# Decoder layer with routed experts, one core: GpSimd's constants for the cross attention written in other slots of the block pipeline

**Profile.** One profiled execution on the slowest core, in us unless ns is written; L12 is line 12 of the kernel. 1 busy time (PEld: TensorE's weight loads), 2 busy tenths in 40 slices (PEclk: granted clock), 3 DMA queues, 4 the chain that ended last, 5 costly groups with the idle time before them and its releaser, 6 DMA issues.

```text
span 901.1 us, 17207 instructions
## 1 busy us (share of the span) xinstructions
PE 817.0 (91%) x5453; PEld 539.0 (60%) x5453; DVE 695.9 (77%) x2188; ACT 543.5 (60%) x1398; POOL 558.4 (62%) x621
## 2 busy tenths in 40 slices
PE   5799999998689999999889999999989989989994
PEld 2344444444466666666556666666657656789772
DVE  4788888886688888889777858875886786475797
ACT  3678877885479999998554535434542545454331
POOL 4888888887641333333566748554768868763673
PEclk9899999999779999999999999999999999999997
DMA  8300000000033111000222212221223127354221
GB/s 237 108 1 0 1 1 0 1 1 0 1 101 88 54 54 43 2 2 7 60 66 59 62 34 63 56 54 40 51 64 89 44 59 208 107 176 141 57 61 48
DMA packets 57850, 51.87 MB, mean 58 GB/s; under 512 B 11587, under 2 KB 43043, under 8 KB 57763
## 3 DMA queue, kind: packets, MB, share of 16 engines
q1 hardware_dynamic: 55394, 46.05, 18.6%
q0 software_dynamic: 2304, 4.72, 1.8%
q10 hardware_dynamic: 64, 0.02, 0.0%
HBM read 21.66 MB, written 12.32 MB: 38 GB/s over the span
## 4 chain that ended last, share of the span: by engine, by line
PE 50%; DVE 20%; ACT 12%; POOL 9%; issue 7%; ACTq 0%; POOLq 0%; DVEq 0%
PE psum L1963 6%; PE psum L2105 4%; DVE area L1400 4%; ACT area L1074 4%; PE psum L1930 3%; PE psum L2179 3%; PE psum L1992 3%; PE psum L2293 3%; POOL area L837 3%; PE psum L2257 3%; PE psum L2276 3%; PE psum L2313 3%; PE psum L1970 2%; PE psum L1826 2%; PE psum L1947 2%
## 5 line engine op out<-in xcount | busy, mean ns | idle before, releaser
L928 POOL TENSOR_TENSOR area<-area,rinv 128x512 f32<-128x512 f32 x64 | 94.0, 1469 | 82.8 <-DVE rinv L1726 82.1
L1400 DVE SCALAR_TENSOR_TENSOR area<-psum,ccol,cs 128x512 f32<-128x512 f32 x128 | 89.9, 744 | 41.4 <-PE psum L1963 41.4
L1223 ACT ACTIVATE area<-psum,negmax 128x128 f32<-128x128 f32 (+1 forms) x256 | 103.6, 422 | 17.2 <-DVE negmax L1419 17.0
L1074 ACT ACTIVATE area<-area,negmax 128x256 f32<-128x256 f32 x256 | 109.3, 513 | 0.2
L1412 DVE CUSTOM_DVE_ANT_0 area<-psum,area 128x256 f32<-128x256 f32 x256 | 93.2, 420 | 13.9 <-PE psum L1915 13.4
L1211 ACT ACTIVATE area<-psum 128x512 f32<-128x512 f32 x32 | 19.1, 597 | 128.3 <-PE psum L2313 128.3
L1963 PE MATMUL psum<-area,qkw 128*128 128x512 f32 x128 | 72.9, 651 | 11.8 <-DVE area L1406 4.1
L1930 PE MATMUL psum<-ident,area 128*128 128x128 f32 x512 | 70.6, 278 | 9.8 <-DVE area L1449 7.3
L1419 DVE TENSOR_REDUCE negmax<-psum 128x2 f32<-128x512 f32 (+1 forms) x128 | 64.9, 548 | 4.7 <-PE psum L1992 4.7
L1930 PEld LDWEIGHTS psum<-ident,area 128*128 128x128 f32 x512 | 56.7, 142 | 19.1 <-issue 12.5
L2105 PE MATMUL psum<-area 128*128 128x512 f32 x128 | 63.6, 601 | 1.0
(11 more groups left out here) (303 smaller groups left out, 2097.3 us busy)
## 6 DMA issues: line engine op xcount, KB each, us to landing
area<-area SPq DMA_DIRECT2D x256, 64.0 KB
slot_out<-area SPq DMA_DIRECT2D x17, 256.0 KB, 2.3
area<-slot_in SPq DMA_DIRECT2D x8, 512.0 KB, 4.0
slot_in<-gate SPq DMA_DIRECT2D x5, 768.0 KB, 4.7
area<-in_L_ffn_re_w SPq DMA_DIRECT2D x14, 256.0 KB
area<-in_mask_BxSxS_ik SPq DMA_DIRECT2D x8, 256.0 KB, 3.7
area<-in_L_attn_W SPq DMA_DIRECT2D x5, 256.0 KB, 6.1
area<-in_x SPq DMA_DIRECT2D x4, 256.0 KB, 3.4
```

What stands on the lines that cost most here:

```text
L928: pool.tensor_tensor(p4, p4, rinv[:, u % 4, 0:4].unsqueeze(2).to_broadcast([128, 4, w]), ALU.mult)\
L1074: last = act.activation(P[:, n % 4, r, mm, :], P[:, n % 4, r, mm, :], ACT.Exp, bias=negmax[:, n % 4, r, mm:mm + 1], scale=-1.0)
L1223: last = act.activation(Pc[:, u % 4, r, mm, 0:w], psum[:, 2 * (u % 2) + r, mm * w:(mm + 1) * w], ACT.Exp, bias=negmax[:, u % 4, r, mm:mm + 1],
L1400: last = nc.vector.scalar_tensor_tensor(rp[:, w, j, :].rearrange("p (b n) -> p b n", b=2), bank[7].rearrange("p (b n) -> p b n", b=2), cco ...
```

**Old kernel.**

| | before |
|---|---|
| median of 3 | 903.59 us (902.9 to 905.5) |
| profiled execution, time and span | 902.9 us, span 901.1 us |
| PE busy | 817.0 us (91%) |
| DVE busy | 695.9 us (77%) |
| ACT busy | 543.5 us (60%) |
| POOL busy | 558.4 us (62%) |

**Reference program.**

```python
for i in range(4):                        # first stage: 4 blocks, linear attention and feed-forward
    residual = x
    q = x @ Wq[i] + bq[i]; k = x @ Wk[i] + bk[i]; v = x @ Wv[i] + bv[i]
    Q = elu(q) + 1.0; K = elu(k) + 1.0
    KV = einsum('nsh,nsh->nh', K, v); Ksum = sum(K, axis=1)
    V = Q * KV[:, None, :] * (1.0 / (Q * Ksum[:, None, :] + 1e-06))
    a = gelu(gelu(V @ Wo[i] + bo[i]))
    x = ln(a + residual)
    x = ln(gelu(gelu(x @ W1[i] + b1[i]) @ W2[i] + b2[i]) + x)
x = layernorm(x0 + x)
x = layernorm(x + cross_attention(x, ctx_1024, mask, 16 heads))    # second stage
x = layernorm(x + self_attention_and_31_experts_top_3(x))          # third stage
```

**Modification.** The 16 placing copies leave their table. `ones_column` runs at the end of slot 2, after the last operation of that slot, and two placing copies run at the end of each of slots 3 to 10. Nothing else differs.

```diff
-        PLACING_AFTER = {(1, "e1"): (0,), (1, "sum1"): (1, 2, 3, 4), (2, "em"): (5, 6), (2, "e1"): (7, 8), (2, "sum1"): (9, 10, 11, 12),
-                         (4, "sum2"): (13,), (5, "sum2"): (14,), (6, "sum2"): (15,)}
...
-                    if (s, what) == (1, "e1"):
-                        ones_column()
-                    for i in PLACING_AFTER.get((s, what), ()):
-                        placing(i)
                     for c in POOL_AHEAD.get((s, what), ()):
                         context_step(c)
+                if s == 2:
+                    ones_column()
+                if 3 <= s < 11:
+                    placing(2 * s - 6)
+                    placing(2 * s - 5)
```

**Effect.** Slower: a run takes 0.6% more time than it did.

The change took 909.1 us (median of 6, 908.63 to 911.22) against 903.69 us (median of 6) before: ratio 1.006, 95% interval [1.0046, 1.0074], so 5.4 us slower. The profiled execution took 908.73 us, its span is 907.0 us. Timed a second time on another occasion, it took 909.1 us again against 905.26 us: ratio 1.0039, [1.0024, 1.0055].

What follows compares the result with a forecast made beforehand. After about 30 us of loads and pipeline filling, a 12.78 us loop with GpSimd on its chain of waits bounds the kernel; 903.6 + 1.6 (memsets) + 2.4 (copies) = 907.6, said as 907.4 us, range 904.6 to 909.4.

Steps and rivals of the forecast that it cites:

- its sum: Whole kernel: 903.6 + 1.6 + 2.4 = 907.6 us, said as 907.4 us because some may be absorbed.
- The memset term: End of slot 2: memsets before an em idle only 0.23 us make it 1.75 us later; 1.6 us reach the chain.
- The copy term: End of slots 3 to 10: a 1.03 us pair before an em idle 0.70 us, about 0.3 us eight times, 2.4 us.
- the other outcome that the prediction named: Loop: jitter mostly swallows the second copy; with the memset paid for, 903.8 us; chance of within 0.3% 0.26.
- Slots 1 and 2: Thirteen copies and two memsets leave; the chain there runs through VectorE and TensorE without GpSimd, so no gain counted.
- the prediction's way to the other side: Slot 2: earlier sum1 lets transposes start some 2 us sooner, paying for the memset; 903.8 us; chance of within 0.3% 0.26.
- Single copies: Slots 4 to 6: the single copies had fitted into em's idle time, so removing them gives nothing back.

**Why the prediction was right.**

**The forecast** was 907.4 us, 3.8 us slower than 903.6 us; measured were 5.4 us at first and 3.8 us in the second comparison. The measured 909.1 us lies in its range of 904.6 to 909.4 us, near the top. That the second difference is just the 3.8 us of the forecast is in part luck: the forecast took 0.2 us off its sum for work that might be absorbed, and none was; and it started from 903.6 us, where the kernel before took 905.2 and 905.3 us in the later comparisons.

**Main cause.** In the block pipeline the first GpSimd operations of a slot (em, e1, root2 and sum1) stand on the chain of waits, and em, the first, had little idle time in front of it. The change put GpSimd work there that is longer than the idle time. With the memsets alone at the end of slot 2, em of slot 3 started at 45.82 us instead of 44.13, and the kernel took 906.94 us against 905.17. With the pairs of copies alone in front of em, a turn of the loop took 13.05 us instead of 12.78. With the same pairs moved behind scale2, the operation after sum1, into a gap of 1.14 us, the kernel took 905.1 us against 905.26: nothing. So the cost is not the work but the 0.3 us by which a pair of 1.0 us exceeds an idle time of 0.70 us, eight times, and the 1.7 us by which two memsets exceed 0.23 us.

The prediction described one loop: sum1 releases TensorE's transposes, and these lead back through ScalarE's exp to em. That was so before the change. With the copies the loop closes another way: sum1 (to 64.59 us), TensorE's transposes (64.64), VectorE's statistics (65.33), GpSimd again (66.72), the two copies (70.42) and em (71.44), without ScalarE. em's 0.70 us of idle time were what this second loop lacked to the length of the first; a pair of copies is 0.3 us longer than that, and makes the second loop the longer one.

**The memset term** (predicted: em 1.75 us later, 1.6 us of it on the chain) measured 1.69 us between em of slot 2 and em of slot 3. Nearly all of it stayed, since the end of sum1 and the transposes had been only about 0.1 us apart; TensorE's idle time of 0.98 us before the transposes at 51.56 us shows that it now waits for GpSimd.

**The copy term** (predicted 0.3 us eight times, 2.4 us) measured 0.29 us per turn, 2.3 us in all, in the trace of the change, and 2.2 us with the pairs alone. So the other outcome that the prediction named, in which the loop swallows most of the second copy, did not come.

**Slots 1 and 2.** The prediction counted no gain from taking the memsets and thirteen copies out of them, and that was right. GpSimd sat idle there instead: 3.94 us in front of sum1 at 23.60 us and 1.32 us in front of sum1 at 35.59 us in the timeline after, each time for ScalarE. sum1 of slot 2 came 5.65 us after em, before the change 5.66, and not the 2 us sooner of the prediction's way to the other side. The memsets and thirteen copies had been in idle time or ahead of work that something else held back.

**Single copies.** The prediction had them fit into em's idle time at no cost, and that was right: with one copy in each of 13 slots em still waited 0.18 us for ScalarE, and the kernel took 903.9 us against 905.17.

**What the sum left out.** It counted no difference in TensorE's clock, and the first comparison gave 5.4 us where the terms make 4.0. The spans of the two profiled executions even differ by 5.9 us, with a mean granted clock of 0.978 before and 0.974 after; the kernel before took 903.0 us at 0.978 and 905.2 us at 0.974, means of 4 and 10 executions. The clock's share shows in two places. In the profiled execution the pipeline's drain took 1.6 us longer although nothing in it was changed. TensorE's timeline of the change timed again, in the drain:

```profile
213.12 0.66 PE L1825 MATMUL psum<-ident,rT 128*128 128x128 f32 x4 [0.56 <-POOL rT L723]
214.25 1.98 PE L2067 MATMUL psum<-area 128*128 128x512 f32 x2 [0.47 <-DVE area L1517]
216.02 2.77 PE L2095 MATMUL psum<-area 128*128 128x512 f32 x4
```

TensorE's timeline with the copies alone, the same work:

```profile
211.62 0.66 PE L1825 MATMUL psum<-ident,rT 128*128 128x128 f32 x4 [0.57 <-POOL rT L723]
212.74 1.13 PE L2067 MATMUL psum<-area 128*128 128x512 f32 x2 [0.47 <-DVE area L1517]
213.70 1.88 PE L2095 MATMUL psum<-area 128*128 128x512 f32 x4
```

After the same idle times (0.57 and 0.47 us) two matmuls took 1.98 us where they take 1.13, and four 2.77 where they take 1.88, so that the six of them took 4.54 us from start to end and not 2.84. The granted clock was 1.00, which is 2.4 GHz, with the copies alone (212 to 216 us), and 0.60 and 0.55 of that in the two stretches from 214 to 218 us of the other: it was at its lower level, 1.2 GHz, for most of them. These 1.7 us account for the 1.6 us of the drain. And over many executions time follows the mean granted clock within one kernel: the kernel before took 901.1 us at 0.983 and 906.3 us (mean of 16) at 0.972. Grouped by clock, the change costs 3.7 to 4.3 us in every group. The mean clock was 0.974 for both kernels, over 20 and 46 executions. What the first timing shows beyond 4.0 us lies in the kernel before, which took 903.69 us in that one and 905.17 and 905.26 us in the later ones, while the change took 909.1 us in both. That a higher mean clock made it fast there is likely but not shown: of those executions only the profiled one has its clock on record (902.9 us at 0.978).

The Trainium skill, TensorE: Matmul & The Clock Gate, section What's actually happening, says that the gate's periods run freely and do not begin with the kernel, so that the same kernel finds it in different phases. The spread of one unchanged kernel with its mean clock is in keeping with that; no run here shows the phase itself.

**Left open.** All three traces with the memsets at the end of slot 2 have the clock's fall between 209 and 227 us (granted clock 0.91), and the four without have none there (1.00). Later, between 227 and 270 us, the clock falls in all seven. Over executions the mean clock does not separate the kernels, so a lasting link would have to be made up for elsewhere; traces of only seven executions can't decide it. Why TensorE's first matmuls took from 2.58 to 3.60 us, and where the 0.7 us in front of the first gather of the profiled execution come from, is open too.

**What to carry to other kernels.**

In a software pipeline like this one, work on an engine that is 60% busy is free only in a gap long enough for it: find the engine's idle times within one turn, with what ended them, and compare each with the length of what is to be put there. An idle time on the loop tells how much shorter the engine's own loop is than the one that binds; beyond it the other loop takes over, and the excess is paid in every turn. Two idle times of the same turn (0.70 and 1.14 us) decided here between 2.3 us of cost and none for the same eight pairs. Where the expected difference is half a per cent, compare executions of equal mean granted clock as well as medians.

**What the runs showed of the hardware.**

The mean granted clock of an unchanged kernel varied from 0.972 to 0.983 between executions, and with it the time from 907.8 to 901.1 us, about 0.5 us per 0.001. That spread of 6.7 us is more than the 4.0 us that the change costs, and the medians of one and the same change differed from those before by 5.4 us in one comparison and by 3.8 us in another.
